# Second cross attention: the coming batch's context turned by transposing DMAs in place of TensorE matmuls, and two PSUM banks for the maxima

## Chip, cores and metric

The kernel runs on one core of one Trainium2 chip. The metric is the device time of one execution in microseconds (us), lower being better. Each kernel is run several times, and the median counts.

## What is computed

The reference is a perceiver of two levels: cross attention, self attention and a mixture of experts, twice. The change touches the second cross attention alone. It lets 8 batches of 64 latent rows (width 256) look at 1601 context rows (width 192), with 16 heads of 64:

```python
def _L1_xattn_ref(x, context, g_x, b_x, g_c, b_c, Wq, Wk, Wv, Wo):
    xn = layer_norm(x, g_x, b_x)
    cn = layer_norm(context, g_c, b_c)
    q = (xn @ Wq).reshape(B, N, H, DH).transpose(0, 2, 1, 3)
    k = (cn @ Wk).reshape(B, M, H, DH).transpose(0, 2, 1, 3)
    v = (cn @ Wv).reshape(B, M, H, DH).transpose(0, 2, 1, 3)
    sim = jnp.einsum('bhid,bhjd->bhij', q, k) * scale
    attn = jax.nn.softmax(sim, axis=-1)
    out = jnp.einsum('bhij,bhjd->bhid', attn, v)
    return out.transpose(0, 2, 1, 3).reshape(B, N, INNER) @ Wo
```

## The kernel before

Engines are named PE (TensorE), DVE (VectorE), ACT (ScalarE), POOL (GpSimd) and SP (SyncE, which only issues DMAs here). Each engine runs its own list of instructions in order and waits on semaphores; the order is written out by hand.

**How the attention is laid out.** The key weights are folded into the queries ahead of the loop, so a score is a product of a folded query (width 192) with the normalised context itself, and the values are the context too. All 16 heads x 64 rows of a batch are 1024 query columns. The context's 1601 rows are 13 tiles of 128 (the last has 65). To keep precision with 16-bit operands, the context is split in a high half `ch` and a low half `cl`, both 16-bit, with context rows on the partitions. The scores need it the other way round, with the 192 context columns on the partitions: that is `ct`, which holds for each tile three blocks of 128x128 (columns 0 to 127 high, the same low, and the remaining 64 columns high and low in one block). `c5` holds the 64 high columns of the third block again, with a row of ones under them that carries the shift of the softmax.

**The loop** (the block from L2856) runs over 8 batches `b`, and each batch over 13 ticks `n`, one a tile. The work of the running batch in a tick is: PE scores tile `n` in two halves (`score`, five matmuls of 512 columns each, L2929); ACT takes the exponential of each half twice, to 32 and to 16 bits (L2980, L2981); DVE subtracts the two (L3030); PE weighs tile `n - 1` with both halves (`weigh`, three kinds of matmul of 192 or 193 columns, L2943, L2945, L2947) into four PSUM banks that gather the sums.

**Beside it the next batch `j = b + 1` is prepared**, one or two tiles a tick. `tiles(k)` spreads 13 tiles over 10 ticks: ticks 0, 3 and 6 have two (0 and 1, 4 and 5, 8 and 9), the others one. A tile goes through these steps:

- in its tick, DVE takes mean and variance (L2645, L2647), and POOL the root (L2657, L2659);
- one tick later DVE normalises it (L2652), ACT writes the high half (L3001), and DVE at the end of its tick writes the low half (L3015, L3016), which raises the semaphore `c_lo`;
- two ticks later PE turns it: three matmuls with the identity into the PSUM bank `psT` (L2895 to L2897), from which ACT copies `ct` (L2986) and `c5` (L2987). There is one such bank, so the next tile's turn waits for these copies;
- three ticks later PE multiplies it with the next batch's queries, in two jobs of eight matmuls (L2907), into the PSUM bank `psM`, and DVE takes the maxima of each job (L3023). There is one such bank too, so each job waits for DVE to have reduced the one before.

Within a tick PE's list interleaves these: first maxima job, first score, a turn, second maxima job, second score, a turn, then further maxima jobs ahead of the two weighings (`body` of the PE block). At the end of a batch the maxima become the shift of the next batch: DVE reduces them, PE spreads the shift with eight small matmuls (`spread_shift`, one half in `psM` and one in `psT`), and ACT copies it below the queries (L3005).

`Bank` counts what was filled and what was taken. `free(name)` is the count that a job has to wait for before it may write its bank:

```python
def free(self, name, turn=0):
    if self.banks > 1:
        return max(self.names.index(name) + 2 - self.banks, 1)
    return turn * len(self.names) + (self.names.index(name) + 1)
```

SP's queue has little in this loop: per batch it waits twice for `c_lo` and loads the two parts of the batch after the next into `raw` (L387).

A block before the loop (L2686 on) does the same preparation for batch 0, with banks of its own.

Of the kernel before, what the change touches and what calls it, by code (L numbers as in the profile page):

```python
# [2562 lines left out]
class Bank:  # L2563
# [26 lines left out]
def stage_l1_cross(core, ready, coming, after):  # L2590
# [28 lines left out]
    t_names = [j for n in range(KT) for j in t_jobs(n)] + ["sh1"]  # L2619
    m_names = [j for n in range(KT) for j in m_jobs(n)] + ["sh0"]  # L2620

    with ExitStack() as ctx:
# [43 lines left out]
        ch, cl = lsb("ch", [P, 2, KT, VW + CB], F16), lsb("cl", [P, 2, KT, CD], F16)  # L2666
# [19 lines left out]
        with ExitStack() as pctx, nc.Block() as block:  # L2686
# [35 lines left out]
            def _(pe):  # L2722
                def turn_tile(m):
# [3 lines left out]
                    pe.matmul(ps[:, 0:P], ch[:, 0, m, 1:1 + P], core.ident16[:, :], start=True, stop=True)  # L2727
                    pe.matmul(ps[:, P:2 * P], cl[:, 0, m, 0:P], core.ident16[:, :], start=True, stop=True)
                    pe.matmul(ps[:, 2 * P:3 * P], ch[:, 0, m, 1 + P:1 + P + 2 * CB], core.ident16[:, :], start=True, stop=True)\
# [46 lines left out]
            def _(act):  # L2776
                def context_hi(m):
                    act.wait_ge(zeroed.sem, zeroed.at(0, m))
                    act.activation(ch[:, 0, m, 1:VW], raw[:, m, :], ACT.Copy).then_inc(c_hi.sem, 1)
# [30 lines left out]
            def _(dve):  # L2810
                def context_lo(m):
                    dve.wait_ge(c_hi.sem, c_hi.at(0, m))
                    dve.tensor_tensor(ch[:, 0, m, VW:VW + CB], raw[:, m, P:CD], ch[:, 0, m, 1 + P:VW], ALU.subtract)
                    dve.tensor_tensor(cl[:, 0, m, :], raw[:, m, :], ch[:, 0, m, 1:VW], ALU.subtract).then_inc(c_lo.sem, 1)
# [14 lines left out]
                dve.memset(ch[:, :, :, 0:1], 1.0).then_inc(made, 1)  # L2829
# [26 lines left out]
        with ExitStack() as pctx, nc.Block() as block:  # L2856
# [3 lines left out]
            bT = Bank(one_bank(bank("psT")), sem("T_filled_loop"), sem("T_taken_loop"), t_names)  # L2860
            bM = Bank(one_bank(bank("psM")), sem("M_filled_loop"), sem("M_taken_loop"), m_names)
# [24 lines left out]
            def _(pe):  # L2886
                def side(job, b, j, slot, turn):

                    kind = job[0]
                    ps = (bT if kind == "t" else bM).bank(job)  # L2890
                    if kind == "t":
                        m = int(job[1:])
                        pe.wait_ge(c_lo.sem, c_lo.at(j, m))
                        pe.wait_ge(bT.taken, bT.free(job, turn))
                        pe.matmul(ps[:, 0:P], ch[:, slot, m, 1:1 + P], core.ident16[:, :], start=True, stop=True)  # L2895
                        pe.matmul(ps[:, P:2 * P], cl[:, slot, m, 0:P], core.ident16[:, :], start=True, stop=True)
                        pe.matmul(ps[:, 2 * P:3 * P], ch[:, slot, m, 1 + P:1 + P + 2 * CB], core.ident16[:, :],  # L2897
                                  start=True, stop=True).then_inc(bT.filled, 1)
                    elif kind == "m":
                        m, c = [int(v) for v in job[1:].split(".")]  # L2900
                        keys = P if m < KT - 1 else TAIL
                        pe.wait_ge(bT.taken, bT.left(f"t{m}", turn))
                        pe.wait_ge(bM.taken, bM.free(job, turn))
                        for g in range(4):
                            cols = slice((4 * c + g) * P, (4 * c + g + 1) * P)
                            for i, (q, x) in enumerate(((qAh, 0), (qSB, 2))):
                                ins = pe.matmul(ps[:, g * P:g * P + keys], q[:, j, cols], ct[:, slot, m, x * P:x * P + keys],  # L2907
                                                start=(i == 0), stop=(i == 1))
                        ins.then_inc(bM.filled, 1)

                def spread_shift(j, turn):
                    pe.wait_ge(shifted.sem, shifted.at(j, 0))
                    for c, bank in enumerate((bM, bT)):
                        ps = bank.bank(f"sh{c}")
                        pe.wait_ge(bank.taken, bank.free(f"sh{c}", turn))
# [3 lines left out]
                        ins.then_inc(bank.filled, 1)  # L2919

                def score(n, c, b, s):
                    u, keys = 2 * n + c, (P if n < KT - 1 else TAIL)
                    if n == 0 and c == 0:
                        pe.wait_ge(bM.taken, bM.left("sh0", b, 1))
                        pe.wait_ge(bT.taken, bT.left("sh1", b, 1))
# [8 lines left out]
                def weigh(n, c, b, s):  # L2934
# [5 lines left out]
                    for g in range(4 * c, 4 * c + 4):  # L2940
                        cols, o = slice(g * P, (g + 1) * P), g // 2 * 512 + g % 2 * VW
                        first = n == 0 and g % 2 == 0
                        pe.matmul(psO[:, o:o + VW], eh[0:keys, e, cols], ch[0:keys, s, n, 0:VW],  # L2943
# [3 lines left out]
                        ins = pe.matmul(psO[:, o:o + VW], el[0:keys, e, cols], ch[0:keys, s, n, 0:VW],  # L2947
# [4 lines left out]
                def body(b, j, slot, turn, more):  # L2952
                    s = 1 - slot
                    for n in range(KT):
                        ms, ts = (m_jobs(n), t_jobs(n)) if more else ([], [])
                        work = [(score, n, 0), (score, n, 1)] + ([(weigh, n - 1, 0), (weigh, n - 1, 1)] if n else [])
                        for k in range(max(len(work), len(ms), len(ts))):
# [405 lines left out]
```

## Time and profile before

| | us |
|---|---|
| median of 3 runs (1651.89 to 1653.42) | 1652.07 |
| the profiled execution | 1645.46 |
| its span, from the first to the last instruction | 1643.7 |
| PE busy in the span | 1420.5 |
| DVE busy | 1028.3 |
| ACT busy | 793.1 |
| POOL busy | 295.3 |
| the 16 DMA engines: share of the span that the kernel's queue took | 15.5% |

Sums of busy time are taken over the whole span. Matmuls overlap one another in the array, and their ends are modelled, so a matmul row of 0.22 us can be followed by the next after 0.06 us; the time that PE needs is read from start to start. Idle time is what lies between the modelled end and the next start. The loop of the second cross attention lies between 707 and 1275 us.

### The profile page before, as it was taken

What the parts mean: (1) busy time and instruction counts of PE and PEld (TensorE: products, weight loads), DVE (VectorE), ACT (ScalarE), POOL (GpSimd) and SP (SyncE); (2) the same over time, 40 slices, a digit from 0 to 9 for tenths busy, and PEclk for the clock granted to TensorE, in tenths of its full rate; (3) what the DMA queues carried; (4) which work ended last, traced back from release to release, by engine and by line L of the source; (5) the groups of instructions that cost most, each with busy time, mean ns of one, the idle gap of its engine ahead of it and who ended that gap; (6) DMA issues with size and microseconds to landing.
All of it is one profiled execution on the core that took longest, in us unless ns stands there. A gap on an engine that the chain in (4) does not pass through costs nothing. (4 is left out here: it accounts for less than half of the span.)

```text
span 1643.7 us, 41024 instructions
## 1 busy us (share of the span) xinstructions
PE 1420.5 (86%) x16750; PEld 1055.8 (64%) x16750; DVE 1028.3 (63%) x2440; ACT 793.1 (48%) x1501; POOL 295.3 (18%) x443
## 2 busy tenths in 40 slices
PE   3999999976977797789999999999999988985798
PEld 2777777753554673457677677767777545674697
DVE  4566666643676757766767676676753335577964
ACT  1766666642434623545555555555555224434621
POOL 1433333312321002011212111121200021201000
PEclk9999999997997998999999999999999999996999
DMA  2311411001123520001000000100000420034500
GB/s 83 92 48 51 145 48 47 7 9 31 26 91 112 165 84 12 21 2 32 18 16 18 16 18 16 33 18 16 1 1 1 154 51 14 14 103 148 174 2 15
DMA packets 55939, 80.27 MB, mean 49 GB/s; under 512 B 9304, under 2 KB 37404, under 8 KB 55756
## 3 DMA queue, kind: packets, MB, share of 16 engines
q1 hardware_dynamic: 55756, 77.65, 15.5%
q8 instruction: 136, 2.23, 0.6%
q14 instruction: 47, 0.39, 0.1%
HBM read 71.86 MB, written 0.52 MB: 44 GB/s over the span
## 5 line engine op out<-in xcount | busy, mean ns | idle before, releaser
L2980 ACT ACTIVATE y<-l1x_psS_loop 128x512 f32<-128x512 f32 (+1 forms) x208 | 124.2, 597 | 232.6 <-PE l1x_psS_loop L2929 224.9
L2947 PE MATMUL l1x_psO_loop<-l1x_ch,l1x_el 128*128 128x193 f16 (+1 forms) x832 | 205.8, 247 | 0.0
L2943 PE MATMUL l1x_psO_loop<-l1x_ch,l1x_eh 128*128 128x193 f16 (+1 forms) x832 | 205.8, 247 | 0.0
L2945 PE MATMUL l1x_psO_loop<-l1x_cl,l1x_eh 128*128 128x192 f16 (+1 forms) x832 | 205.1, 247 | 0.0
L3030 DVE TENSOR_TENSOR l1x_el<-y,l1x_eh 128x512 f16<-128x512 f32 (+1 forms) x208 | 141.1, 681 | 67.6 <-ACT l1x_eh L2981 65.6
L3023 DVE TENSOR_REDUCE l1x_tops<-l1x_psM_loop 128x4 f32<-128x512 f32 (+1 forms) x182 | 122.2, 671 | 95.1 <-PE l1x_psM_loop L2907 95.0
L766 ACT ACTIVATE l0x_e<-l0x_psS,l0x_rn 128x1024 f32<-128x1024 f32 x104 | 115.9, 1114 | 25.3 <-PE l0x_psS L653 24.1
L2929 PE MATMUL l1x_psS_loop<-l1x_qAh,region 128*128 128x512 f16 (+1 forms) x416 | 123.8, 379 | 4.9 <-ACT l1x_eh L2981 2.7
L2981 ACT ACTIVATE l1x_eh<-l1x_psS_loop 128x512 f16<-128x512 f32 (+1 forms) x208 | 123.0, 591 | 0.0
L2907 PE MATMUL l1x_psM_loop<-region,l1x_qAh 128*128 128x128 f16 (+1 forms) x728 | 98.2, 217 | 17.0 <-DVE l1x_tops L3023 16.9
L2657 POOL TENSOR_SCALAR l1x_rstd<-l1x_aggr 128x1 f32<-128x1 f32 x91 | 31.0, 341 | 454.4 <-DVE l1x_aggr L2647 454.0
L576 POOL TENSOR_TENSOR l0x_rn<-l0x_kss,minus_half 128x1 f32<-128x1 f32 x104 | 71.3, 685 | 213.0 <-DVE l0x_kss L809 213.0
L2907 PE MATMUL l1x_psM_loop<-region,l1x_qSB 128*128 128x128 f16 (+1 forms) x728 | 98.2, 217 | 0.0
L2907 PEld LDWEIGHTS l1x_psM_loop<-region,l1x_qAh 128*128 128x128 f16 x728 | 69.3, 97 | 29.3 <-issue 27.0
L754 ACT ACTIVATE l0x_ksq<-l0x_psP 128x256 f32<-128x256 f32 x104 | 39.8, 383 | 100.0 <-PE l0x_psP L630 100.0
L653 PE MATMUL l0x_psS<-l0x_qb,l0x_kh 64*128 64x256 f16 x832 | 86.9, 273 | 0.0
L2945 PEld LDWEIGHTS l1x_psO_loop<-l1x_cl,l1x_eh 128*128 128x128 f16 (+1 forms) x832 | 81.5, 98 | 6.5
L2943 PEld LDWEIGHTS l1x_psO_loop<-l1x_ch,l1x_eh 128*128 128x128 f16 (+1 forms) x832 | 81.5, 98 | 6.3
L2947 PEld LDWEIGHTS l1x_psO_loop<-l1x_ch,l1x_el 128*128 128x128 f16 (+1 forms) x832 | 81.3, 98 | 0.0
L802 DVE TENSOR_TENSOR l0x_ksum<-l0x_ksq 128x128 f32<-128x128 f32 x104 | 34.9, 335 | 74.2 <-ACT l0x_ksq L754 73.7
L2929 PE MATMUL l1x_psS_loop<-l1x_q,region 65*128 65x512 f16 (+1 forms) x208 | 79.3, 381 | 0.0
L2929 PE MATMUL l1x_psS_loop<-l1x_qSB,region 128*128 128x512 f16 (+1 forms) x208 | 78.8, 379 | 0.0
(517 smaller groups left out, 4083.3 us busy)
## 6 DMA issues: line engine op xcount, KB each, us to landing
region<-in_c_l_experts SPq DMA_DIRECT2D x32, 512.0 KB, 4.5
region<-in_c_l_experts SPq DMA_DIRECT2D x36, 384.0 KB, 4.1
region<-in_c_ctx SPq DMA_DIRECT2D x8, 672.0 KB, 4.5
l0x_cA<-in_c_ctxT SPq DMA_DIRECT2D x24, 192.0 KB, 2.5
l0x_cB<-in_c_ctxT SPq DMA_DIRECT2D x48, 96.0 KB, 2.6
region<-in_c_ctx SPq DMA_DIRECT2D x8, 576.0 KB, 4.1
l0x_cA<-in_c_ctxT SPq DMA_DIRECT2D x8, 256.0 KB, 2.8
l0x_cB<-in_c_ctxT SPq DMA_DIRECT2D x16, 128.0 KB, 3.0
```

Of the source, the lines that this page charges most:

```text
L576: pool.tensor_tensor(rn[:, g % 2:g % 2 + 1], kss[:, g % 2:g % 2 + 1], core.minus_half[:, 0:1], ALU.pow)\
L653: ins = pe.matmul(psS[:, g % 2, a, c * HQ * N:(c + 1) * HQ * N], k[part, g % 2, cols], qb[part, g // KT, q, c, :, :].rearrange("p h q -> p ...
L766: act.activation(e32[:, g % 2, :], psS[:, g % 2, :, :].rearrange("p a n -> p (a n)"), ACT.Exp, scale=rn[:, g % 2:g % 2 + 1]).then_inc(expe ...
L2907: ins = pe.matmul(ps[:, g * P:g * P + keys], q[:, j, cols], ct[:, slot, m, x * P:x * P + keys], start=(i == 0), stop=(i == 1))
L2929: ins = pe.matmul(psS[0:keys, c * 512:(c + 1) * 512], x[0:rows, s, n, k:k + keys], q[0:rows, bass.ds(b, 1), c * 512:(c + 1) * 512].rearran ...
L2943: pe.matmul(psO[:, o:o + VW], eh[0:keys, e, cols], ch[0:keys, s, n, 0:VW], start=first, stop=False, skip_group_check=True)
L2945: pe.matmul(psO[:, o + 1:o + VW], eh[0:keys, e, cols], cl[0:keys, s, n, :], start=False, stop=False, skip_group_check=True)
L2947: ins = pe.matmul(psO[:, o:o + VW], el[0:keys, e, cols], ch[0:keys, s, n, 0:VW], start=False, stop=(n == KT - 1), skip_group_check=True)
L2980: act.activation(e32[0:keys, c, :], ps, ACT.Exp)
L2981: act.activation(eh[0:keys, e, c * 512:(c + 1) * 512], ps, ACT.Exp).then_inc(exped.sem, 1)
L3023: dve.tensor_reduce(tops[:, 4 * c:4 * c + 4, m], bM.bank(job)[:, :].rearrange("p (g k) -> p g k", k=P)[:, :, 0:keys], AX.X, ALU.max).then_ ...
L3030: dve.tensor_tensor(el[0:keys, e, c * 512:(c + 1) * 512], e32[0:keys, c, :], eh[0:keys, e, c * 512:(c + 1) * 512], ALU.subtract).then_inc( ...
```

## The change

In the loop, SP turns the tiles: for each tile, once its low half is written, three DMAs with `transpose=True` move 128x128 blocks of 16-bit elements from `ch` and `cl` straight into `ct`. PE's turning matmuls, their bank and ACT's copy to `ct` go; ACT still makes `c5`, from `ct`. Two semaphores `turned` count the landed DMAs of even and odd tiles; SP starts a tile only after the tile two before has landed. PE's maxima job and ACT's `c5` copy wait for the tile's count. The bank that is freed goes to the maxima, which have two now, and `free` counts over the turns of the loop also with two banks. The column of ones in `ch` moves from column 0 to column 15, and the high half begins at column 16. The block before the loop still turns its tiles on PE, with the new columns.

```diff
@@ class Bank
         if self.banks > 1:
-            return max(self.names.index(name) + 2 - self.banks, 1)
+            return max(turn * len(self.names) + self.names.index(name) + 2 - self.banks, 1)
@@ stage_l1_cross
-    t_names = [j for n in range(KT) for j in t_jobs(n)] + ["sh1"]
-    m_names = [j for n in range(KT) for j in m_jobs(n)] + ["sh0"]
+    m_names = [j for n in range(KT) for j in m_jobs(n)] + ["sh0", "sh1"]
+
+    ONE = 15
+    HI = ONE + 1
+    LO = ONE + VW
...
@@ the loop's block
-            bT = Bank(one_bank(bank("psT")), sem("T_filled_loop"), sem("T_taken_loop"), t_names)
-            bM = Bank(one_bank(bank("psM")), sem("M_filled_loop"), sem("M_taken_loop"), m_names)
+            bM = Bank(one_bank(bank("psM", 2)), sem("M_filled_loop"), sem("M_taken_loop"), m_names, 2)
+
+            turned = [sem(f"turned{k}") for k in range(2)]
+            TURNS = 16 * 3
+
+            def turned_tile(eng, n):
+                if n >= 0:
+                    eng.wait_ge(turned[n % 2], TURNS * (n // 2 + 1))
+
+            copied = Count(sem("copied"), KT)
@@ sync
-                for b in range(B - 2):
-                    sp.wait_ge(c_lo.sem, c_lo.at(b, KT + SPLIT - 1))
-                    load_context(sp, b + 2, 0)
-                    sp.wait_ge(c_lo.sem, c_lo.at(b, KT + KT - 1))
-                    load_context(sp, b + 2, 1)
+                def turn_tile(j, slot, m):
+                    nth = (j - 1) * KT + m
+                    turned_tile(sp, nth - 2)
+                    sp.wait_ge(c_lo.sem, c_lo.at(j, m))
+                    for to, src in ((ct[:, slot, m, 0:P], ch[:, slot, m, HI:HI + P]),
+                                    (ct[:, slot, m, P:2 * P], cl[:, slot, m, 0:P]),
+                                    (ct[:, slot, m, 2 * P:3 * P], ch[:, slot, m, HI + P:HI + P + 2 * CB])):
+                        sp.dma_start(to, src, transpose=True).then_inc(turned[nth % 2], 16)
+
+                for b in range(B - 1):
+                    for m in range(KT):
+                        turn_tile(b + 1, (b + 1) % 2, m)
+                        if b + 2 < B and m in (SPLIT - 1, KT - 1):
+                            load_context(sp, b + 2, 0 if m < KT - 1 else 1)
@@ tensor
-                    if kind == "t":
-                        m = int(job[1:])
-                        pe.wait_ge(c_lo.sem, c_lo.at(j, m))
-                        pe.wait_ge(bT.taken, bT.free(job, turn))
-                        pe.matmul(ps[:, 0:P], ch[:, slot, m, 1:1 + P], core.ident16[:, :], start=True, stop=True)
-                        pe.matmul(ps[:, P:2 * P], cl[:, slot, m, 0:P], core.ident16[:, :], start=True, stop=True)
-                        pe.matmul(ps[:, 2 * P:3 * P], ch[:, slot, m, 1 + P:1 + P + 2 * CB], core.ident16[:, :],
-                                  start=True, stop=True).then_inc(bT.filled, 1)
...
-                        pe.wait_ge(bT.taken, bT.left(f"t{m}", turn))
-                        pe.wait_ge(bM.taken, bM.free(job, turn))
...
+                    turned_tile(pe, turn * KT + m)
+                    pe.wait_ge(bM.taken, bM.free(job, turn))
...
@@ scalar
-                def take(job, b, j, slot, turn):
-                    act.wait_ge(bT.filled, bT.full(job, turn))
-                    ps, m = bT.bank(job), int(job[1:])
-                    act.activation(ct[:, slot, m, :], ps[:, 0:3 * P], ACT.Copy)
-                    act.activation(c5[0:CB, slot, m, :], ps[0:CB, 2 * P:3 * P], ACT.Copy).then_inc(bT.taken, 1)
...
+                        for c in range(2):
+                            exp(n, c, b, s)
+                            if c == 0:
+                                for m in (tiles(n - 3) if more else []):
+                                    turned_tile(act, turn * KT + m)
+                                    act.activation(c5[0:CB, slot, m, :], ct[0:CB, slot, m, 2 * P:3 * P], ACT.Copy)\
+                                        .then_inc(copied.sem, 1)
```

On PE, in a tick of the loop, the turn stands between a score (L2929) and the second maxima job (L2907). Before:

```order
L2929 MATMUL l1x_psS_loop<-l1x_q,region 128x512
L2895 MATMUL l1x_psT_loop<-ident,l1x_ch 128x128
L2896 MATMUL l1x_psT_loop<-ident,l1x_cl 128x128
L2897 MATMUL l1x_psT_loop<-ident,l1x_ch 128x128
L2907 MATMUL l1x_psM_loop<-region,l1x_qAh 128x128
L2907 MATMUL l1x_psM_loop<-region,l1x_qSB 128x128
L2907 MATMUL l1x_psM_loop<-region,l1x_qAh 128x128
```

And now, where a score is L2939 and a maxima job L2916:

```order
L2939 MATMUL l1x_psS_loop<-l1x_q,region 128x512
L2916 MATMUL l1x_psM_loop<-region,l1x_qAh 128x128
L2916 MATMUL l1x_psM_loop<-region,l1x_qSB 128x128
L2916 MATMUL l1x_psM_loop<-region,l1x_qAh 128x128
L2916 MATMUL l1x_psM_loop<-region,l1x_qSB 128x128
L2916 MATMUL l1x_psM_loop<-region,l1x_qAh 128x128
L2916 MATMUL l1x_psM_loop<-region,l1x_qSB 128x128
```

The three matmuls L2895 to L2897 are gone, and the maxima job follows the score. Its wait for `psT` has become one for the landed DMAs.

SP's queue in the loop, before, is the two context loads of each batch alone (the first rows of the loop's block, one batch and a half):

```order
L2868 UNCONDITIONAL_BRANCH
L387 DMA region<-in_c_ctx 128x7x192
L387 DMA region<-in_c_ctx 128x6x192
L387 DMA region<-in_c_ctx 128x7x192
L387 DMA region<-in_c_ctx 128x6x192
```

And now, around the first load of the first batch:

```order
L2888 DMA_TRANSPOSE region<-l1x_cl 128x128
L2888 DMA_TRANSPOSE region<-l1x_ch 128x128 x2
L2888 DMA_TRANSPOSE region<-l1x_cl 128x128
L2888 DMA_TRANSPOSE region<-l1x_ch 128x128
L387 DMA region<-in_c_ctx 128x7x192
L2888 DMA_TRANSPOSE region<-l1x_ch 128x128
L2888 DMA_TRANSPOSE region<-l1x_cl 128x128
L2888 DMA_TRANSPOSE region<-l1x_ch 128x128 x2
```

Each tile has three DMAs, 39 a batch, and a context load stands behind the DMAs of the seventh tile and of the last.

## Rows read from the trace of the kernel before

**Rows 1.** Page, its span, busiest engines and PE's granted clock in 40 slices

```profile
span 1643.7 us, 41024 instructions
...
PE 1420.5 (86%) x16750; PEld 1055.8 (64%) x16750; DVE 1028.3 (63%) x2440; ACT 793.1 (48%) x1501; POOL 295.3 (18%) x443
...
PEclk9999999997997998999999999999999999996999
```

**Rows 2.** Windows, first and last of six batches (busy us, count)

```profile
core 0: us, PE busy (x) PEld busy (x) DVE busy (x) ACT busy (x) POOL busy (x), PEclk, DMA share, GB/s
781.50:854.50 73.00, 69.54 (x698) 52.04 (x699) 50.52 (x123) 39.75 (x93) 13.36 (x26) 1.00 0.07 19
...
1146.50:1219.50 73.00, 69.54 (x697) 52.00 (x698) 50.53 (x123) 39.77 (x93) 13.35 (x26) 1.00 0.01 2
```

**Rows 3.** Tile psT: duration min/median/max in ns, first and last start; then idle, times

```profile
L2895 PE MATMUL l1x_psT_loop<-ident,l1x_ch x91: 216/219/222, 715.9 to 1208.5; 128*128 128x128 f16 x91
...
L2986 ACT ACTIVATE region<-l1x_psT_loop x91: 497/497/503, 717.1 to 1209.7; 128x384 f16<-128x384 f32 x91
...
  ACT region L2987: 6.3, 19
```

**Rows 4.** Tile psM, the same columns

```profile
L2907 PE MATMUL l1x_psM_loop<-region,l1x_qAh x728: 191/219/220, 720.1 to 1213.7; 128*128 128x128 f16 x168, 128*128 128x65 f16 x14
...
L3023 DVE TENSOR_REDUCE l1x_tops<-l1x_psM_loop x182: 430/693/696, 720.7 to 1214.0; 128x4 f32<-128x512 f32 x168, 128x4 f32<-128x260 f32 x14
...
  DVE l1x_tops L3023: 16.9, 21
```

**Rows 5.** Order of time, tiles 0 and 1 of one batch (start, us, engine, line)

```profile
861.40 0.35 DVE L3016 TENSOR_TENSOR l1x_cl<-region,l1x_ch 128x192 f16<-128x192 f32 x1
...
862.24 0.22 PE L2895 MATMUL l1x_psT_loop<-ident,l1x_ch 128*128 128x128 f16 x1
...
862.30 0.22 PE L2896 MATMUL l1x_psT_loop<-ident,l1x_cl 128*128 128x128 f16 x1
...
864.27 0.22 PE L2895 MATMUL l1x_psT_loop<-ident,l1x_ch 128*128 128x128 f16 x1 [0.62 <-ACT region L2987]
...
866.44 0.22 PE L2907 MATMUL l1x_psM_loop<-region,l1x_qAh 128*128 128x128 f16 x1
```

**Rows 6.** Order of time, tile 3 of the same batch and the maxima ahead

```profile
872.26 0.22 PE L2907 MATMUL l1x_psM_loop<-region,l1x_qAh 128*128 128x128 f16 x1 [0.98 <-DVE l1x_tops L3023]
...
872.90 0.69 DVE L3023 TENSOR_REDUCE l1x_tops<-l1x_psM_loop 128x4 f32<-128x512 f32 x1 [0.79 <-PE l1x_psM_loop L2907]
...
874.25 0.35 DVE L3016 TENSOR_TENSOR l1x_cl<-region,l1x_ch 128x192 f16<-128x192 f32 x1
...
875.27 0.22 PE L2895 MATMUL l1x_psT_loop<-ident,l1x_ch 128*128 128x128 f16 x1
...
878.97 0.22 PE L2907 MATMUL l1x_psM_loop<-region,l1x_qAh 128*128 128x128 f16 x1
```

**Rows 7.** Order of time, SP's queue, two bursts of SBUF to SBUF moves

```profile
83.00 5.99 SPq L533 DMA_DIRECT2D l0x_od<-l0x_o  x8
...
165.02 9.96 SPq L533 DMA_DIRECT2D l0x_od<-l0x_o  x8
```

**Rows 8.** Tile l0x_od: issue in ns, and the DMAs' landing

```profile
L533 SPq DMA_DIRECT2D l0x_od<-l0x_o x64: 507/589/5519, 83.0 to 365.7; - x64
...
DMA to landing us min/median/max: 1.7/2.0/10.6
```

**Rows 9.** Page, the DMA queue, and the same moves (KB each, us to landing)

```profile
q1 hardware_dynamic: 55756, 77.65, 15.5%
...
l0x_od<-l0x_o SPq DMA_DIRECT2D x64, 16.0 KB, 2.0
```

**Rows 10.** Order of time, PE, the end of the same batch

```profile
920.14 0.19 PE L2907 MATMUL l1x_psM_loop<-region,l1x_qAh 128*128 128x65 f16 x1
...
927.49 0.59 PE L2929 MATMUL l1x_psS_loop<-l1x_qAh,region 128*128 128x512 f16 x2
```

More of the change, by code:

```diff
@@ new lines, in side @@
+                    m, c = [int(v) for v in job[1:].split(".")]
+                    ps, keys = bM.bank(job), P if m < KT - 1 else TAIL
+                    turned_tile(pe, turn * KT + m)
+                    pe.wait_ge(bM.taken, bM.free(job, turn))
+                    for g in range(4):
+                        cols = slice((4 * c + g) * P, (4 * c + g + 1) * P)
+                        for i, (q, x) in enumerate(((qAh, 0), (qSB, 2))):
+                            ins = pe.matmul(ps[:, g * P:g * P + keys], q[:, j, cols], ct[:, slot, m, x * P:x * P + keys],
+                                            start=(i == 0), stop=(i == 1))
@@ L2911, in spread_shift @@
+                    ins.then_inc(bM.filled, 1)
                 def spread_shift(j, turn):
                     pe.wait_ge(shifted.sem, shifted.at(j, 0))
[L2913 to L2915 removed]
+                    for c in range(2):
+                        ps = bM.bank(f"sh{c}")
+                        pe.wait_ge(bM.taken, bM.free(f"sh{c}", turn))
                         for g in range(4):
@@ L2954, in body @@
                     for n in range(KT):
-                        ms, ts = (m_jobs(n), t_jobs(n)) if more else ([], [])
+                        ms = m_jobs(n) if more else []
                         work = [(score, n, 0), (score, n, 1)] + ([(weigh, n - 1, 0), (weigh, n - 1, 1)] if n else [])
-                        for k in range(max(len(work), len(ms), len(ts))):
+                        for k in range(max(len(work), len(ms))):
                             if k < len(ms):
@@ L2992, in body @@
                     for n in range(KT):
-                        ts = t_jobs(n) if more else []
-                        for k in range(max(2, len(ts))):
-                            if k < 2:
-                                exp(n, k, b, s)
-                            if k < len(ts):
-                                take(ts[k], b, j, slot, turn)
+                        for c in range(2):
+                            exp(n, c, b, s)
[4 more added lines that the diff above has]
+                                        .then_inc(copied.sem, 1)
                         for m in tiles(n - 1) if more else []:
                             act.wait_ge(zeroed.sem, zeroed.at(j, m))
-                            act.activation(ch[:, slot, m, 1:VW], raw[:, m, :], ACT.Copy).then_inc(c_hi.sem, 1)
-                    for c, bank in enumerate((bM, bT)) if more else ():
-                        ps = bank.bank(f"sh{c}")
-                        wait_apart(act, bank.filled, bank.full(f"sh{c}", turn), core.spare)
+                            act.activation(ch[:, slot, m, HI:LO], raw[:, m, :], ACT.Copy).then_inc(c_hi.sem, 1)
+                    for c in range(2 if more else 0):
+                        ps = bM.bank(f"sh{c}")
+                        wait_apart(act, bM.filled, bM.full(f"sh{c}", turn), core.spare)
                         act.activation(q5[DH:DH + 1, j, c * 512:(c + 1) * 512], ps[DH:DH + 1, :], ACT.Copy)\
-                            .then_inc(bank.taken, 1)
+                            .then_inc(bM.taken, 1)
                 turns(act, body)
```

45 lines of the change are left out of this document (16 added, 29 removed).

## The prediction

> **What bounds the kernel now.** I read four views, in this order. The page says that PE is the busy engine and that its clock is full in the middle of the span [rows 1]. The table of windows cuts the second cross attention's loop at its batches: six batches in the middle take 73.00 us each, with PE busy for 69.5 us of it, DVE for 50.5 us, ACT for 39.8 us, and a granted clock of 1.00 in all six, which is the 2.4 GHz level [rows 2]. So a batch is set by PE, and only what leaves PE, or what PE waits for, can shorten it. The views of the two PSUM tiles that the change touches then say how much of PE's time they hold [rows 3, 4], and the order of time says how far ahead of its use a context tile is ready [rows 5, 6].
>
> The loop runs 8 batches. Seven of them prepare the next batch and have the work that is changed; the last has none. The profiled execution took 1645.46 us against a median of 1652.07 us, 6.6 us apart. I work out a difference in the profiled execution and take it off the median.
>
> **What is removed.** (a) The turning matmuls: 91 tiles x 3 = 273. Each is listed with about 0.22 us, but the next one starts 0.055 to 0.06 us later [rows 5], so PE gets back 273 x 0.056 = 15.3 us. (b) PE's wait for the one turning bank, which ACT must empty first: 6.3 us in 19 places [rows 3]. Idle time is counted from the modelled end of the matmul before, some 0.16 us after the moment when the next could have started (0.22 less 0.06), so it is 6.3 + 19 x 0.16 = 9.3 us. (c) PE's wait for the one bank of maxima, which DVE must reduce first: 16.9 us in 21 places [rows 4], and with the same addition 16.9 + 21 x 0.16 = 20.3 us. With two banks a maxima job needs the reduction of the job two before. In a tick with two tiles the waiting job is the fourth, and the second job's reduction is long done by then: DVE has only the third and fourth reductions behind its subtraction. I take all of (c). Sum: 15.3 + 9.3 + 20.3 = 44.9 us, 6.4 us a batch. That is the most that the change can give, and 73.0 would become 66.6 us.
>
> (d) ACT loses 91 copies of 128x384 at 0.497 us [rows 3] and keeps 91 small ones, now out of SBUF. ACT is not the bound, so this counts nothing. (e) DVE keeps its work: 50.5 us in a batch of 66.6 us is 76%, so it does not become the bound over a batch. In ticks with two tiles it comes close to PE; it catches up in the single-tile tick behind, so I put zero here and keep a rival for it.
>
> **What is added.** Each tile now needs three transposing DMAs of 32 KB on SP's queue, issued when DVE has written the low half (L3016 before), and PE, and ACT behind it, waits for them. Behind PE's wait stand the tile's maxima and then the scores of the running batch, so a late transfer stops the whole loop. Time in hand now: tile 0's low half ends at 861.40 + 0.35 = 861.75 and its maxima start at 866.44, 4.69 us later [rows 5]. Of these, two groups of turning matmuls (0.34) and one wait for the bank (0.62 + 0.16 = 0.78) go, which leaves 3.6 us. For tile 3 it is 874.25 + 0.35 = 874.60 to 878.97, 4.37 us [rows 6]; one group of matmuls goes (0.17), PE comes 0.98 + 0.16 = 1.14 us earlier, and DVE, whose fourth reduction sat idle for 0.79 us behind the same wait, at most 0.79 us earlier: 4.37 - 0.17 - 0.35 = 3.9 us. Tiles 7 and 11 stand like tile 3. The second tile of a pair has two scores and two maxima jobs of PE's time more.
>
> The time needed is not in the trace: it has no transposing DMA. The nearest rows are the small SBUF to SBUF moves of the first stage: eight of them go out in 5.99 us, 0.75 us each [rows 7], and one has landed 2.0 us after its issue (1.7 at the least) [rows 8]; each moves 16 KB [rows 9]. By these the third DMA of a tile is issued after 2 x 0.75 = 1.5 us and lands at 1.5 + 2.0 = 3.5 us, or, if landing counts from the end of an issue of 0.59 us, at 4.1 us. Against 3.6 and 3.9 us that is hidden or just not. Low end: hidden everywhere, nothing. High end: if each 32-byte piece went as a packet of its own at the queue's mean, 15.5% x 16 x 1643.7 / 55756 = 0.073 us [rows 9], a DMA would hold 1024 x 0.073 / 16 = 4.7 us. I take the moves' rows, because they are the same kind of transfer between the same memories, and charge the middle between hidden and 4.1 us: about 1.1 us a batch over the tight tiles, 8 us in all.
>
> SP's queue also carries the two context loads of a batch. Each now stands behind the DMAs of a tile and the wait for the tile two before, later than now by about three issues and a landing; the loaded tiles are first read several ticks later, so this costs nothing. The first column of `ch` moves from 0 to 15, which changes no instruction's size.
>
> **Sum:** 44.9 - 8 = 37 us less, 1652 - 37 = **1615 us**.
>
> **The rivals.** *One after another (slower).* The three DMAs of a tile do not overlap, and each needs a whole short landing, 1.7 us [rows 8]. Then 5.1 us a tile is above the 3.6 to 3.9 us in hand, and since 39 DMAs in line take 66.3 us, the queue paces the batch. From the batch's start at 854.5, 73.0 us before the next one's at 927.49 [rows 10], to tile 0's low half at 861.75 are 7.25 us; from tile 12's first maxima at 920.14 to the next batch's first score another 7.35 us. That makes 7.25 + 66.3 + 7.35 = 80.9 us in place of 73.0: 7 x 7.9 = 55 us more, **1707 us**. It decides once a DMA costs more than some 1.3 us in line: a stall at one tick gives the next tile the same time in hand, so about five stalls a batch count, and 6.4 us of gain are gone when each is 1.3 us, with the tile at 4.9 to 5.2 us. For it: the row of an issue burst that took 9.96 us for eight, 1.25 us each [rows 7]. Against it: the 5.99 us burst and a queue that is nearly empty here, a DMA share of 0.07 [rows 2].
> The Trainium skill, page "VectorE: DVE Perf Modes", section "The three transpose paths", puts a 128x128 transpose of two-byte data at 390 ns on TensorE and 1309 ns on the DMA crossbar, so it speaks against this change; no run here shows a transposing DMA yet. By its figure three in line are 3.9 us, and with a landing behind them an estimate comes out some 30 us above the kernel before. The same skill, page "Advanced Engine Details and Errata", section "X-Bar Transpose (TRN2)", calls such DMAs as fast as plain ones, which would leave the whole gain.
>
> *The gain is eaten (near nothing to half).* The issue costs 1.25 us each: 2 x 1.25 + 2.0 = 4.5 us, so 0.9 us late at tile 0 and 0.6 us at the single tiles, and the second tile of a pair, six issues behind, is late as well; 3 to 6.4 us a batch come back, 1630 to 1652 us. Or DVE takes the place of the bank waits in the ticks with two tiles: then (c) returns, 20 us, and the time is 1635 us.
> *Far end (much slower).* 4.7 us each in line: 7.25 + 39 x 4.7 + 7.35 = 198 us a batch, 875 us more, some 2520 us. For it nothing but the missing row; against it, no packet size in the trace costs that.
> *It does not do what it says:* a bank or transfer count that is always met would leave the waits where they are; the order of the instructions shows the turning matmuls gone and two banks, so I give it little.
>
> **How the numbers follow.** The forecast (25 to 45 us less) gets 0.45; the eaten gain 0.17 (0.09 still faster, 0.05 same, 0.03 slower); one after another, and what lies between it and no change, 0.28; the far end 0.08; nothing done 0.02 (same). So faster by over 0.2% (3.3 us, about what a measurement of this kernel can tell from no change) 0.54, same 0.07, slower 0.39. The range starts at the full gain, 1652 - 48 = 1604 us, with 3 us for the spread of runs, and reaches to one after another, 1710 us: the far end and the slower part of that rival, some 0.18, are left out. The forecast's own range is 1604 to 1627 us.
>
> **What would show it.** Right: batches of 66 to 68 us with PE above 95% busy, no wait of PE on a reduction, waits on transposing DMAs below 0.5 us each, a tile's third DMA landed within 4.1 us of L3016's end. Wrong: batches at or over 73 us whose maxima wait for the DMA queue at every single tile (one after another), or PE's maxima still waiting for DVE (step c), or a time in hand below 3.5 us because DVE's low half comes later than I think (step e). A landing over 5 us would be the step that failed.

## The result and the profile after

| | us |
|---|---|
| before, median of 4 runs (1650.54 to 1653.42) | 1651.98 |
| changed, median of 4 runs (1677.10 to 1682.17) | 1678.34 |
| ratio, with its 95% interval | 1.0163 (1.0144 to 1.0183) |

The change is 26.4 us slower; 37 us faster was forecast. The time lies inside the range given, on the other side of the kernel before. The page of the changed kernel, first the span, the engines' sums and PE's granted clock, to be read against [rows 1]:

```profile
span 1675.2 us, 40656 instructions
...
PE 1418.8 (85%) x16477; PEld 1044.5 (62%) x16477; DVE 1030.0 (61%) x2440; ACT 761.5 (45%) x1410; POOL 294.9 (18%) x443
...
PEclk9999999987888998999999999999999889996999
```

PE has 273 matmuls fewer, and yet the span is longer. The windows of the loop, cut at the changed kernel's own batches (busy us and count by engine, then the granted clock):

```profile
core 0: us, PE busy (x) PEld busy (x) DVE busy (x) ACT busy (x) POOL busy (x), PEclk, DMA share, GB/s
707.00:785.50 78.50, 68.03 (x658) 49.89 (x658) 48.98 (x119) 36.97 (x82) 12.72 (x26) 1.00 0.15 34
785.50:861.30 75.80, 68.10 (x660) 49.90 (x660) 50.56 (x123) 35.72 (x80) 13.31 (x26) 1.00 0.15 35
861.30:939.30 78.00, 69.63 (x658) 51.28 (x658) 50.79 (x122) 35.40 (x80) 13.31 (x26) 0.98 0.15 34
...
1092.60:1171.40 78.80, 69.67 (x659) 50.62 (x660) 50.71 (x123) 35.32 (x80) 13.25 (x26) 0.98 0.14 34
...
sum 540.30, PE 479.75 PEld 351.07 DVE 353.45 ACT 249.69 POOL 92.53; mean PE 68.54 PEld 50.15 DVE 50.49 ACT 35.67 POOL 13.22
```

Without the first, the six batches take (540.30 - 78.50) / 6 = 77.0 us, against 73.00 [rows 2]. PE is busy for 68 to 70 us of them, so about 8 us are idle, where it was 3.5 (73.00 less 69.54). The table of waits for the loop says for what (engine and line that waits, what it waits for, us in total, times, longest; PEld is PE's loading of weights):

```profile
PEld l1x_psM_loop L2916 <- DMA region<-l1x_ch: 78.3, 73, 2.5
...
PE l1x_psM_loop L2916 <- DMA region<-l1x_ch: 56.3, 63, 2.3
...
ACT region L3000 <- DMA region<-l1x_ch: 14.5, 18, 2.0
```

PE's waits of [rows 3, 4], on ACT's copies and on DVE's reductions, are gone. In their place stands one row: the maxima job waits for a transposing DMA, 56.3 us in 63 places, nine a batch. The line that issues these DMAs, with the duration of an issue in ns (min/median/max) and the landing counted from it, answers to [rows 8]:

```profile
L2888 SPq DMA_TRANSPOSE region<-l1x_ch x182: 1093/1231/2594, 716.3 to 1237.5; - x182
L2888 SPq DMA_TRANSPOSE region<-l1x_cl x91: 1217/1233/2353, 717.6 to 1236.2; - x91
...
DMA to landing us min/median/max: 2.2/2.4/5.6
```

An issue holds SP's queue for 1.23 us (the median). The moves from whose rows the forecast was made took 0.589 us and landed after 2.0 [rows 8]. Tile 0 of one batch in order of time (start, us, engine, line) shows what that does, against [rows 5]; the last two rows are PE's waits for tiles 1 and 2:

```profile
946.28 0.35 DVE L3019 TENSOR_TENSOR l1x_cl<-region,l1x_ch 128x192 f16<-128x192 f32 x1
...
946.71 1.10 SPq L2888 DMA_TRANSPOSE region<-l1x_ch  x1
...
947.85 1.23 SPq L2888 DMA_TRANSPOSE region<-l1x_cl  x1
...
949.13 2.51 SPq L2888 DMA_TRANSPOSE region<-l1x_ch  x2
...
951.58 0.23 PE L2916 MATMUL l1x_psM_loop<-region,l1x_qAh 128*128 128x128 f16 x1 [1.21 <-DMA region<-l1x_ch]
...
956.14 0.23 PE L2916 MATMUL l1x_psM_loop<-region,l1x_qAh 128*128 128x128 f16 x1 [1.33 <-DMA region<-l1x_ch]
...
959.66 0.23 PE L2916 MATMUL l1x_psM_loop<-region,l1x_qAh 128*128 128x128 f16 x1 [0.44 <-DMA region<-l1x_ch]
```

The low half ends at 946.63. The third DMA is issued 2.50 us later (the row of two issues holds it and the next tile's first), and the maxima start 4.95 us after the low half, on its landing. Without the 1.21 us of idle time, and the 0.16 us that a modelled end hides, PE would have been there at 950.21, 3.58 us after the low half. The time in hand is the 3.6 us forecast for tile 0; the time needed is not. The second tile of a pair has its last DMA sixth in line, and its stall in the same batch was 1.33 us. The tile behind the pair waits too, 0.44 us: the queue is still busy with the pair, and its first DMA is issued only 3.6 us after its low half. Over the seven batches, 16.9 of the 56.3 us fall on the first tiles of pairs (0, 4, 8), 12.1 on the second ones (1, 5, 9), 19.7 on the tiles behind a pair (2, 6, 10), and 7.6 on the other four.

### The profile page after: what moved, and what is told of

The parts are those of the page before. It is cut to its first block and busy times, and to the rows that moved or that the text cites. A ratio compares the mean times of both kernels' runs of the same rounds, so it can differ in the third digit from the quotient of the medians.

```text
span 1675.2 us, 40656 instructions
## 1 busy us (share of the span) xinstructions
PE 1418.8 (85%) x16477; PEld 1044.5 (62%) x16477; DVE 1030.0 (61%) x2440; ACT 761.5 (45%) x1410; POOL 294.9 (18%) x443
## 5 line engine op out<-in xcount | busy, mean ns | idle before, releaser
L2916 PE MATMUL l1x_psM_loop<-region,l1x_qAh 128*128 128x128 f16 (+1 forms) x728 | 100.1, 219 | 56.9 <-DMA region<-l1x_ch 56.3
L2939 PE MATMUL l1x_psS_loop<-l1x_qAh,region 128*128 128x512 f16 (+1 forms) x416 | 124.4, 381 | 4.4 <-ACT l1x_eh L2989 3.0
L2916 PEld LDWEIGHTS l1x_psM_loop<-region,l1x_qAh 128*128 128x128 f16 x728 | 68.6, 98 | 86.8 <-DMA region<-l1x_ch 78.3
L2916 PE MATMUL l1x_psM_loop<-region,l1x_qSB 128*128 128x128 f16 (+1 forms) x728 | 99.2, 218 | 0.0
L754 ACT ACTIVATE l0x_ksq<-l0x_psP 128x256 f32<-128x256 f32 x104 | 39.6, 381 | 100.1 <-PE l0x_psP L630 100.1
L2939 PE MATMUL l1x_psS_loop<-l1x_q,region 65*128 65x512 f16 (+1 forms) x208 | 79.5, 382 | 0.0
L2939 PE MATMUL l1x_psS_loop<-l1x_qAl,region 128*128 128x512 f16 (+1 forms) x208 | 79.2, 381 | 0.0
```

Of the source, the lines that this page charges most:

```text
L2939: ins = pe.matmul(psS[0:keys, c * 512:(c + 1) * 512], x[0:rows, s, n, k:k + keys], q[0:rows, bass.ds(b, 1), c * 512:(c + 1) * 512].rearran ...
```

## The experiments

Ten kernels were run in three groups, each group beside the kernel before on the same chip; ratios are against that kernel (medians 1650.51, 1650.79 and 1651.94 us in the three). Two theories stood against each other at first. By the one, everything forecast on PE was gained, and the lateness of the transposing DMAs costs more than that. By the other, these DMAs disturb the engines or the SBUF while they run, or the gain on PE was never there.

**Do the DMAs cost anything if nobody waits?** `e5_aside` is the kernel before, with `ch` laid out as in the change, and with the same 273 transposing DMAs on SP's queue into a scratch tile that nothing reads (the lines of the layout are left out below).

```diff
+        aside = lsb("aside", [P, 2, 3 * P], F16)
...
+                    for to, src in ((aside[:, nth % 2, 0:P], ch[:, slot, m, HI:HI + P]),
+                                    (aside[:, nth % 2, P:2 * P], cl[:, slot, m, 0:P]),
+                                    (aside[:, nth % 2, 2 * P:3 * P], ch[:, slot, m, HI + P:HI + P + 2 * CB])):
+                        sp.dma_start(to, src, transpose=True).then_inc(turned[nth % 2], 16)
...
```

> Edit: the kernel before (turned on PE, one bank for each) with the changed kernel's layout of the high half, and with the three transposing DMAs of each tile issued beside it into a scratch tile that nobody reads. Theory (only waiting costs): 1648 to 1657 us, the time of the kernel before, with issues of 1.23 us on SP. Rival (traffic, or the new layout of the high half with its odd first column at 15): 1665 to 1680 us.

Measured: 1652.34 us, ratio 1.0016 (1.0000 to 1.0031). The DMAs ran as in the change:

```profile
L2889 SPq DMA_TRANSPOSE l1x_aside<-l1x_ch x182: 1093/1232/2327, 717.2 to 1212.3; - x182
...
DMA to landing us min/median/max: 2.2/2.4/5.9
```

Beside the engines' work they cost 5 us at the interval's end, and 1.8 by the medians. So contention with the engines is not the cause of the 26 us, nor of the 63 us between forecast and result.

**Is it the transposing, or any DMA there?** `e10_plain` is the changed kernel with plain copies of the same blocks, in the same places and under the same waits. The blocks are then not turned, so the scores are not those of the reference; PE, ACT and DVE run the same instructions.

```diff
-                        sp.dma_start(to, src, transpose=True).then_inc(turned[nth % 2], 16)
+                        sp.dma_start(to, src).then_inc(turned[nth % 2], 16)
```

> Edit: the changed kernel with the same DMAs, same blocks and same waits, but plain copies in place of transposing ones, so the scores are taken from context blocks that were not turned. It puts the price of the prediction (plain moves) in the place of the measured one. Theory (only the size of the issue was wrong): issues of 0.5 to 0.75 us, the third lands 3.3 to 3.7 us behind the low half, batches of 66 to 67.5 us, 1605 to 1620 us. Rival (something else in the change costs the time): 1640 us or more.

Measured: 1606.84 us, ratio 0.9740 (0.9714 to 0.9766). The issuing line again, and PE's wait from the table of waits:

```profile
L2888 SPq DMA_DIRECT2D region<-l1x_ch x182: 464/571/1582, 715.4 to 1165.5; - x182
L2888 SPq DMA_DIRECT2D region<-l1x_cl x91: 592/602/1896, 716.0 to 1164.8; - x91
...
DMA to landing us min/median/max: 1.7/1.9/3.7
```

```profile
PE l1x_psM_loop L2916 <- DMA region<-l1x_ch: 0.9, 3, 0.3
```

With issues of 0.57 to 0.60 us and landings of 1.9 us, a little below what the forecast took (0.75 and 2.0), the wait all but vanishes and the gain is whole. The same program with transposing DMAs is some 71 us slower. The step that failed is the price of the DMA.

**One DMA fewer, one more.** `e3_two_dmas` leaves the low block's DMA out, and the scores read the high block in its place, so they lack the product with the context's low half (columns 0 to 127). `e4_half_blocks` moves the low block with two DMAs of 64 rows, four a tile.

```diff
@@ e3_two_dmas
-            TURNS = 16 * 3
+            TURNS = 16 * 2
...
-                                    (ct[:, slot, m, P:2 * P], cl[:, slot, m, 0:P]),
...
-                    passes = ((ct, 0, qAh, P), (ct, P, qAh, P), (ct, 0, qAl, P), (ct, 2 * P, qSB, P), (c5, 0, q5, DH + 1))
+                    passes = ((ct, 0, qAh, P), (ct, 0, qAl, P), (ct, 0, qAl, P), (ct, 2 * P, qSB, P), (c5, 0, q5, DH + 1))
@@ e4_half_blocks
-            TURNS = 16 * 3
+            TURNS = 16 * 4
...
-                                    (ct[:, slot, m, P:2 * P], cl[:, slot, m, 0:P]),
+                                    (ct[:, slot, m, P:P + N], cl[0:N, slot, m, 0:P]),
+                                    (ct[:, slot, m, P + N:2 * P], cl[N:P, slot, m, 0:P]),
```

> Edit: the changed kernel without the DMA that turns the low block; the second score pass multiplies the high block with the low queries once more, so the scores lack the product with the low half of the context (columns 0 to 127). Everything else, the maxima's place too, is as in the changed kernel. Theory (issues in line): the last DMA of a tile is issued 1.2 us behind the low half and lands at 3.6 to 3.7 us, which is what is in hand: 66.5 to 68.5 us a batch, 1612 to 1628 us. Rival (one DMA's landing is what is late, however many there are): 1665 us or more. Rival (traffic): a third of the slowdown goes, about 1669 us.

> Edit: the changed kernel with the low block of each tile turned by two DMAs of 64 context rows in place of one of 128; the same bytes, four DMAs a tile. It tells whether the issue of 1.23 us belongs to the DMA or to its size. Theory a (a price for each DMA): all issues near 1.23 us, 5.1 us of SP's time a tile, the queue paces the batch at 83 to 87 us, 1730 to 1775 us. Theory b (a price for the rows): the half blocks are issued in about 0.6 us each, and the time stays at 1670 to 1690 us.

Measured: two DMAs 1613.21 us, ratio 0.9778 (0.9757 to 0.9800); four DMAs 1784.98 us, 1.0802 (1.0771 to 1.0834). PE's wait with two, from the table of waits:

```profile
PE l1x_psM_loop L2915 <- DMA region<-l1x_ch: 6.5, 15, 1.0
```

The issuing line with four, where `l1x_cl` is the half block, and who waited for it:

```profile
L2889 SPq DMA_TRANSPOSE region<-l1x_ch x182: 1093/1227/2537, 717.3 to 1348.2; - x182
L2889 SPq DMA_TRANSPOSE region<-l1x_cl x182: 1088/1229/2320, 718.6 to 1347.0; - x182
...
  PE l1x_psM_loop L2917: 132.5, 74
```

A DMA of half the rows has the same issue, 1.229 against 1.227 us, and the same landing of 2.4 us. The price is one per DMA, at these two sizes. The four-DMA kernel came out above what either theory expected. Its windows show the rest: in four batches PE's mean granted clock was between 0.91 and 0.98, and PE was busy for up to 75.8 us a batch, where the change has 68.54 on average:

```profile
987.00:1082.00 95.00, 75.80 (x659) 53.61 (x658) 50.67 (x123) 35.41 (x80) 13.34 (x26) 0.91 0.12 28
```

**Issue the first DMA earlier.** The first DMA reads the high half alone, so `e8_high_first` issues it when ACT has written that, ahead of the low half.

```diff
+                    sp.wait_ge(c_hi.sem, c_hi.at(j, m))
+                    sp.dma_start(ct[:, slot, m, 0:P], ch[:, slot, m, HI:HI + P], transpose=True).then_inc(turned[nth % 2], 16)
                     sp.wait_ge(c_lo.sem, c_lo.at(j, m))
-                    for to, src in ((ct[:, slot, m, 0:P], ch[:, slot, m, HI:HI + P]),
-                                    (ct[:, slot, m, P:2 * P], cl[:, slot, m, 0:P]),
+                    for to, src in ((ct[:, slot, m, P:2 * P], cl[:, slot, m, 0:P]),
```

> Edit: the same in the changed kernel itself, maxima where they are there. Theory (issues in line): the high half is ready some 0.7 us ahead of the low one, so the third DMA lands that much earlier, 4.2 us behind the low half in place of 4.9; with five to ten late tiles a batch 2 to 4 us a batch come back, 1648 to 1665 us. Rival (the queue's total of issues paces the batch, not the latency of a tile): 1672 us or more.

Measured: 1651.66 us, ratio 1.0015 (1.0001 to 1.0029), 27 us below the changed kernel and inside its theory. The queue carries the same 39 issues a batch, so the rival, by which their total paces the batch, does not hold. The wait in the table of waits went from 56.3 to

```profile
PE l1x_psM_loop L2917 <- DMA region<-l1x_ch: 35.8, 51, 1.5
```

**Use the tiles later.** `e1_lead` spreads the tiles over 9 ticks in place of 10, and takes each tile's maxima and `c5` a tick later. `e6_late` keeps the 10 ticks and takes the maxima a tick later, the last tile's at the last tick.

```diff
@@ e1_lead
-        return [m for m in range(KT) if m * 10 // KT == k]
+        return [m for m in range(KT) if m * 9 // KT == k]
...
-    m_jobs = lambda n: [f"m{m}.{c}" for m in tiles(n - 3) for c in range(2)]
+    m_jobs = lambda n: [f"m{m}.{c}" for m in tiles(n - 4) for c in range(2)]
... (ACT's c5 copies likewise)
@@ e6_late
-    m_jobs = lambda n: [f"m{m}.{c}" for m in tiles(n - 3) for c in range(2)]
+    tops_at = lambda n: [m for m in range(KT) if min(m * 10 // KT + 4, KT - 1) == n]
+    m_jobs = lambda n: [f"m{m}.{c}" for m in tops_at(n) for c in range(2)]
... (ACT's c5 copies likewise)
```

> Edit: the changed kernel, with the tiles of the coming batch spread over 9 ticks in place of 10, and each tile's maxima and c5 copy one tick later; the DMAs are the same. Theory (the three issues in line): in the changed kernel the third DMA of a tile is issued 2.5 us behind the low half and lands 2.4 us later, 4.9 us in all, where 3.6 to 3.9 us were in hand. One more tick gives about 5 us more, so the waits of PE on DMAs, now some 9 us a batch, go almost entirely: batches of 66.5 to 68 us and 1612 to 1625 us. Rival (traffic: the DMAs slow the engines' own reads and writes, or ACT's copy costs): nothing waits less, 1670 us or more. Rival (DVE becomes the bound once PE no longer waits): 70 us a batch or more, waits on reductions, 1640 us or more.

> Edit: the changed kernel with the tiles prepared in the same ten ticks as before, but each tile's maxima and c5 copy one tick later, at most in tick 12 (which then has tiles 11 and 12). In e1_lead the nine ticks put four pairs close together and SP's 3.84 us a tile fell behind. Theory (issues in line on SP): ten ticks give SP about 5 us a tile, 8.6 us are in hand against 4.9 us (8.4 us for the second tile of a pair), so the waits of PE on DMAs are under 1.5 us a batch: 65.5 to 67.5 us a batch, 1603 to 1622 us, below e1_lead by 10 us or more. Rival (e1_lead lost its time elsewhere, such as to DVE or to long single issues): within 6 us of e1_lead.

Measured: `e1_lead` 1632.46 us, ratio 0.9902 (0.9869 to 0.9935), slower than its theory and faster than its rivals; `e6_late` 1610.51 us, 0.9764 (0.9744 to 0.9784), as its theory. PE's waits, first `e1_lead`, then `e6_late`, from the tables of waits:

```profile
PE l1x_psM_loop L2916 <- DMA region<-l1x_ch: 18.8, 25, 1.9
```

```profile
PE l1x_psM_loop L2917 <- DMA region<-l1x_ch: 4.2, 7, 1.0
```

The miss of `e1_lead` shows a second side of the price. Spread over 9 ticks, the 13 tiles make four pairs in place of three, and a pair is six issues, 7.7 us, where a tick is about 5.4 us (70 / 13). The order of time of `e1_lead` shows the low half of the second tile of such a pair, and SP's queue behind it (a row of two issues is a tile's third DMA and the next tile's first):

```profile
793.95 0.35 DVE L3019 TENSOR_TENSOR l1x_cl<-region,l1x_ch 128x192 f16<-128x192 f32 x1
...
794.56 1.23 SPq L2888 DMA_TRANSPOSE region<-l1x_cl  x1
795.83 3.25 SPq L2888 DMA_TRANSPOSE region<-l1x_ch  x2
799.12 1.24 SPq L2888 DMA_TRANSPOSE region<-l1x_cl  x1
800.40 2.51 SPq L2888 DMA_TRANSPOSE region<-l1x_ch  x2
802.95 1.23 SPq L2888 DMA_TRANSPOSE region<-l1x_cl  x1
```

The queue is busy without a gap. When this low half is done at 794.30, the queue is still at the tile two before (794.56 is its second DMA), and only the second issue of the row at 800.40 is this tile's first, some 7.4 us after the low half. Issues start 1.28 us apart, so the 39 of a batch hold the queue for 50 us, and the nine ticks over which the tiles are spread last about 49. This tile is still in time; of PE's 18.8 us of waits, 16.7 fall on tiles 5, 7, 8 and 11, which the backlog reaches. The backlog is not all: by an estimate, stall by stall, about half of the 18.8 us would be left if every tile's last DMA landed 2.4 us after its issue, the median, and the rest is longer landings. So bunching spends much of the tick that was won.

**What is the second bank of maxima worth?** `e2_lead_one_bank` is `e1_lead`, and `e9_late_one_bank` is `e6_late`, each with one bank. Both halves of the shift then share that bank too, where the kernel before had the turning bank for one of them.

```diff
-            bM = Bank(one_bank(bank("psM", 2)), sem("M_filled_loop"), sem("M_taken_loop"), m_names, 2)
+            bM = Bank(one_bank(bank("psM", 1)), sem("M_filled_loop"), sem("M_taken_loop"), m_names)
```

> Edit: e1_lead with one PSUM bank for the maxima in place of two. It prices the bank where the DMAs do not hide it. Theory: the 20 us of step (c) come back in part or whole, waits of PE on the reductions of 12 to 20 us over the loop, 14 to 20 us above e1_lead, 1628 to 1643 us. Rival (the second bank is worth nothing, the waits it removes only moved): within 4 us of e1_lead.

> Edit: e6_late with one PSUM bank for the maxima in place of two. Theory: with nothing late on the DMA side, step (c) shows whole: waits on reductions of some 15 to 20 us over the loop and 15 to 25 us above e6_late, 1625 to 1636 us. Rival (as in e2_lead_one_bank, some waits only move): 5 to 10 us above e6_late.

Measured: `e2_lead_one_bank` 1639.46 us, ratio 0.9934 (0.9913 to 0.9955), 7 us above `e1_lead`, between the two expectations; `e9_late_one_bank` 1632.61 us, 0.9894 (0.9868 to 0.9920), 22 us above `e6_late`. The table of waits of the former shows PE on DVE's reductions again, and little on DMAs:

```profile
PE l1x_psM_loop L2916 <- DVE l1x_tops L3026: 14.1, 18, 1.0
...
PE l1x_psM_loop L2916 <- DMA region<-l1x_ch: 3.7, 6, 1.0
```

While PE waits for a bank, the DMA lands: 18.8 us of DMA waits in `e1_lead` became 3.7. So the second bank is worth less where DMAs are late. In `e9_late_one_bank` PE waits for the reductions, and seven times for ACT to copy the first half of the shift (L2927 spreads it):

```profile
PE l1x_psM_loop L2917 <- DVE l1x_tops L3027: 14.2, 28, 0.7
...
PE l1x_psM_loop L2927 <- ACT l1x_q L3009: 5.3, 7, 0.8
```

The second wait is in neither the kernel before nor the changed one, as both had another bank for the second half. With 0.16 us added in each place, the reductions cost 14.2 + 28 x 0.16 = 18.7 us and the shift 5.3 + 7 x 0.16 = 6.4. So the 22 us are the worth of the second bank as it is used here, and only the first part of them is step (c).

**Both together.** `e7_late_high_first` is `e6_late` with the early first DMA of `e8_high_first`.

> Edit: e6_late with the first of a tile's three DMAs, the high block, issued as soon as ACT has written the high half, ahead of the wait for the low half. Theory: it takes up to 0.7 us off a single tile's last landing; where e6_late has time in hand that is worth 0 to 5 us. Rival (SP then holds the queue with a wait and disturbs the next tile): slower than e6_late.

Measured: 1605.71 us, ratio 0.9726 (0.9704 to 0.9747): 45 us faster than the kernel before and 73 us faster than the changed one. Two of its batches in the table of windows (columns as above), and the wait in the table of waits:

```profile
774.50:841.00 66.50, 66.31 (x659) 50.43 (x660) 50.34 (x122) 35.70 (x80) 13.25 (x26) 1.00 0.17 40
841.00:907.50 66.50, 66.31 (x659) 50.32 (x659) 50.34 (x122) 35.76 (x80) 13.56 (x26) 1.00 0.17 40
```

```profile
PE l1x_psM_loop L2918 <- DMA region<-l1x_ch: 0.7, 2, 0.6
```

PE is busy for 66.31 of 66.50 us: it is the bound again, as before, with less to do. The prediction's full gain would have made a batch 66.6 us.

## Why the prediction was wrong

**Steps (a), (b) and (c) held.** The turning matmuls and both bank waits left the trace, and where no DMA is late the whole gain is there. One sum joins the runs: 44.9 us of gain, less PE's wait for DMAs with 0.16 us added in each place, as the prediction counted idle time.

| | PE waits, us (times) | 44.9 less waits | measured gain |
|---|---|---|---|
| e7_late_high_first | 0.7 (2) | 43.9 | 45.1 |
| e10_plain | 0.9 (3) | 43.5 | 45.1 |
| e6_late | 4.2 (7) | 39.6 | 40.3 |
| e3_two_dmas | 6.5 (15) | 36.0 | 37.3 |
| e1_lead | 18.8 (25) | 22.1 | 18.0 |
| e8_high_first | 35.8 (51) | 0.9 | -0.9 |
| the change | 56.3 (63) | -21.5 | -26.4 |
| e4_half_blocks | 132.5 (74) | -99.4 | -134.2 |

For step (c) alone, 20.3 us were forecast, and the reductions cost 18.7 us in `e9_late_one_bank`. No run separates (a) from (b). Three rows lose more than the sum. `e1_lead` is 4.1 us short, with an interval that reaches up to a gain of 21.6 us. In the change and in `e4_half_blocks` PE's granted clock was low at times; the last section shows it for the change, where it explains some 3.4 of the 4.9 us. In `e4_half_blocks` PE was busy for 73.65 us a batch on average over four batches, 5.1 more than in the change; over seven batches that is 36 us, about the 34.8 that the sum lacks. The rest was not taken apart.

**Steps (d) and (e) held:** ACT lost its copies (35.7 us a batch, 39.8 before), no DVE wait of PE came in their place, and DVE is busy for 76% of `e7_late_high_first`'s batch, as forecast.

**The step that failed is the time needed, under "What is added".** It took the SBUF to SBUF moves' rows "because they are the same kind of transfer between the same memories": 0.75 us each, 2.0 us to land, the third DMA landed after 3.5 to 4.1 us, 8 us charged. A transposing DMA takes about twice as long on its queue as those moves' median issue. Issues start 1.28 us apart, landing takes 2.4, and the third has landed after 2.50 + 2.4 = 4.9 us. Against 3.6 us in hand that is a stall of 1.3 us at tile 0, and there are nine in a batch: 56.3 + 63 x 0.16 = 66 us, or 9.5 a batch, against a gain of 6.4. The same price decides which tiles are late. The prediction charged its tight tiles (it names 0, 3, 7 and 11) and put nothing on the second tile of a pair and on the tile behind it. At 0.75 us an issue the second tile's last DMA would have landed after 5 x 0.75 + 2.0 = 5.8 us; it landed after 8.3 to 8.7 (medians of tiles 1, 5 and 9), and on the tile behind the pair after 7.7 to 9.1. These six tiles carry 31.8 of the 56.3 us, and 3, 7 and 11 only 4.9.

**The rivals.** "The gain is eaten" had the right price for the issue, 1.25 us, but a landing of 2.0, so 4.5 us for a tile; it also had the second tile of a pair late, and came out at 1630 to 1652. "One after another" had the point from which it turns, a tile at 4.9 to 5.2 us with five stalls a batch. The tile came to 4.9 and the stalls to nine, because the second tile of a pair and the tile behind it are late as well, and some issues and landings are much longer than their medians. Nothing waits for a whole landing between DMAs, as that rival would have it: the next issue follows 0.05 us behind the one before.

The Trainium skill, page "VectorE: DVE Perf Modes", section "The three transpose paths", gives 1309 ns for a 128x128 bf16 transpose on the DMA crossbar; the issues here start 1.28 us apart, so as the step from one DMA to the next the trace agrees, and a landing takes 2.4 us. The estimate drawn from it, some 30 us above the kernel before, is near the 26.4 measured, in part by luck: three whole steps and a landing of 1.7 to 2.0 us make 5.6 to 5.9 us for a tile, with five stalls a batch, where the runs have 4.9 us and nine stalls. The sentence of the Trainium skill, page "Advanced Engine Details and Errata", section "X-Bar Transpose (TRN2)", that such DMAs are as fast as regular ones, does not hold for blocks of this size: 1.23 us of issue against 0.57 to 0.60 for plain copies of the same blocks, and 2.4 against 1.9 us to land. There the measurement decides.

**What stays open.** 27 of the 273 issues in the changed kernel took over 1.5 us, up to 2.6, about 20 us beyond the median in sum, and 52 landed more than 3 us after their issue. By the same estimate as for `e1_lead`, about 40 of the 56.3 us of waits would be left with every last landing at its median, so the price of the common DMA is the larger part. `e5_aside`, where nothing waits, has 24 such issues, up to 2.3 us, and plain copies have a few (up to 1.9 us in `e10_plain`). No run here separates their cause.

## What to carry to other kernels

Price a DMA by a row of its own instruction kind, as issue on its queue plus landing, and by the place in line of the last of the group: here two issues ahead cost the third 2.5 us, about as much as its landing. If no row has that kind, forecast the range between the bounds, and take the bet out of the design: use the data one step later, and issue first the part whose data is ready first. Here that turned a loss of 26 us into a gain of 45. Then check the queue's total against the time over which its work is spread, and look at the work behind a bunch as well as at the bunch itself.

## What the runs showed of the hardware

- An SBUF to SBUF transposing DMA of 16-bit data holds SP's queue for 1.23 us, for 128x128 and for 64x128 elements alike, and lands 2.4 us after its issue begins (medians; a fifth of the landings took over 3 us). Plain copies of the same blocks: 0.57 to 0.60 us and 1.9 us.
- 273 such DMAs beside a full PE, a DVE busy for 69% of a batch [rows 2] and ACT changed the time by a ratio of 1.0016 (1.0000 to 1.0031) in `e5_aside`.
- The clock can fall behind short stalls. In the changed kernel, PE's list in order of time shows a stall of 1.86 us, and soon after it matmuls at 0.31 and 0.37 us in place of 0.22 and 0.25:

```profile
897.48 0.23 PE L2916 MATMUL l1x_psM_loop<-region,l1x_qAh 128*128 128x128 f16 x1 [1.86 <-DMA region<-l1x_ch]
...
897.89 0.31 PE L2916 MATMUL l1x_psM_loop<-region,l1x_qAh 128*128 128x128 f16 x1
...
898.11 0.37 PE L2953 MATMUL l1x_psO_loop<-l1x_ch,l1x_eh 128*128 128x193 f16 x1
```

The windows around it give the granted clock, 0.51 in the middle one, which is the 1.2 GHz level:

```profile
890.00:897.40 7.40, 5.44 (x51) 3.73 (x49) 5.38 (x15) 2.71 (x7) 2.28 (x4) 1.00 0.13 27
897.80:901.20 3.40, 3.40 (x29) 3.27 (x27) 0.75 (x2) 1.18 (x3) 0.49 (x1) 0.51 0.14 23
901.30:904.00 2.70, 2.70 (x32) 2.10 (x30) 2.14 (x5) 0.16 (x1) 0.00 (x0) 1.00 0.80 245
```

At half clock for 3.4 us PE loses 1.7 us. Two of the seven batches have such a stretch (mean clock 0.98), so 3.4 us in all; the other one follows a stall of 1.96 us. Four longer stalls of the same kernel, 2.06 to 2.30 us, lie in batches with a clock of 1.00. In the loop before, which stalled in short pieces too, it was 1.00 in all six batches [rows 2]. So a stall's length alone does not decide it, and that the stalls are the cause is not shown.
